# The recurrence's outputs computed with rows on partitions, the first batches of relative attention moved ahead, fetches sorted, and the keys' stack put before the cell update

**Profiler page.** How to read it: one execution, slowest core, us unless ns; L and a number is a source line. 1 busy time by engine, 2 the same in 40 slices (tenths; PEclk the granted TensorE clock), 3 DMA queues, 4 the chain that set the end, 5 groups by cost and what they waited for, 6 DMA issues and landing times. The chain is left out here.

```text
span 1268.4 us, 39928 instructions
## 1 busy us (share of the span) xinstructions
PE 1060.7 (84%) x11897; PEld 697.3 (55%) x11897; DVE 920.6 (73%) x3418; ACT 820.3 (65%) x1705; POOL 594.3 (47%) x954
## 2 busy tenths in 40 slices
PE   3788888865788988898967688988897659999998
PEld 1455555542455555555543466666665536666665
DVE  3799999954777777777722488898888557777764
ACT  2699999953667777777742688888886323333331
POOL 6899999912333333333312476777777600000000
PEclk9899999995889999999988899999998779999999
DMA  7200000002100000000001588888886340000000
GB/s 198 64 11 9 10 9 8 2 12 59 33 9 8 6 6 6 6 6 6 7 14 52 175 244 234 249 245 246 246 251 192 104 133 9 10 9 8 8 10 17
DMA packets 109870, 93.04 MB, mean 73 GB/s; under 512 B 9378, under 2 KB 107939, under 8 KB 109523
## 3 DMA queue, kind: packets, MB, share of 16 engines
q1 hardware_dynamic: 108722, 91.43, 24.7%
q10 hardware_dynamic: 1056, 0.48, 0.1%
HBM read 53.87 MB, written 38.01 MB: 72 GB/s over the span
## 5 line engine op out<-in xcount | busy, mean ns | idle before, releaser
L905 POOL TENSOR_TENSOR rr<-ms_eps,minus_half 128x32 f32<-128x32 f32 x31 | 168.7, 5443 | 13.4 <-DVE ms_eps L1120 12.8
L601 PE MATMUL psum<-identb,stacks 128*128 128x128 bf16 x1800 | 139.8, 226 | 28.7 <-DVE stacks L594 12.1
L601 PEld LDWEIGHTS psum<-identb,stacks 128*128 128x128 bf16 x1800 | 111.9, 101 | 60.0 <-issue 19.5
L1449 DVE CUSTOM_DVE_ANT_0 summed<-psum,pos_score 128x128 f32<-128x128 f32 x512 | 118.0, 286 | 34.3 <-DMA pos_score<-skew 12.5
L1256 DVE TENSOR_REDUCE rowmax<-psum 128x4 f32<-128x768 f32 x128 | 122.8, 959 | 21.4 <-PE psum L2243 20.2
L2033 ACT ACTIVATE pos_rows<-psum 128x512 f32<-128x512 f32 x72 | 43.0, 597 | 136.6 <-PE psum L2623 129.0
L2481 PE MATMUL psum<-consts,summed 128*128 128x128 f32 x512 | 84.9, 290 | 38.1 <-DVE summed L1455 37.8
L1921 ACT ACTIVATE probsT<-psum 128x512 f32<-128x512 f32 x128 | 76.8, 600 | 53.6 <-PE psum L696 30.2
L1455 DVE TENSOR_TENSOR summed<-summed,topmost 128x512 f32<-128x512 f32 x128 | 94.0, 734 | 4.4 <-issue 0.3
L2481 PEld LDWEIGHTS psum<-consts,summed 128*128 128x128 f32 x512 | 59.7, 146 | 62.1 <-DVE summed L1455 49.5
L2647 PEld LDWEIGHTS psum<-w_down,pos_rows 128*128 128x128 f32 x576 | 74.2, 191 | 35.4 <-issue 25.0
(11 more groups left out here) (339 smaller groups left out, 2803.5 us busy)
## 6 DMA issues: line engine op xcount, KB each, us to landing
skew<-pos_rows SPq DMA_DIRECT2D x128, 258.0 KB, 3.4
pos_score<-skew SPq DMA_DIRECT2D x128, 256.0 KB, 3.8
ctxT<-in_ctx_dram SPq DMA_DIRECT2D x1, 2048.0 KB, 8.1
yT<-in_ctx_dram SPq DMA_DIRECT2D x32, 64.0 KB, 1.8
ctxT<-in_ctx_dram SPq DMA_DIRECT2D x32, 64.0 KB, 1.8
out_dram<-X SPq DMA_DIRECT2D x8, 256.0 KB, 2.3
hidden<-in_x_dram SPq DMA_DIRECT2D x27, 64.0 KB, 1.7
pos_rows<-in_ctx_dram SPq DMA_DIRECT2D x25, 64.0 KB, 1.9
```

What stands on the lines that cost most here:

```text
L601: last = pe.transpose(turned[:, t, :], stacks[:, which, 2 * t:2 * t + 2, :].rearrange("s h k -> s (h k)"), identb[:, :])
L905: pool.tensor_tensor(out=rr[:, par, :], in0=ms_eps[:, :], in1=minus_half[:, :], op=ALU.pow).then_inc(A.rr, 1)
L1449: last = dve.tensor_tensor_reduce(summed[:, r % 2, p, :], P.score_bank[r % 2][:, p, :], pos_score[:, par, (r * PT + p) // SIDE, :, p % SID ...
```

**Timings so far.**

- median of 3 runs: 1267.5 us (1266.44 to 1267.74)
- the profiled execution's own time: 1270.13 us
- its span: 1268.4 us
- busy: TensorE / VectorE / ScalarE / GpSimd: 1060.7 / 920.6 / 820.3 / 594.3 us
- stretch 330 to 640 us (cross-attention loop), TensorE / VectorE busy: 274.01 / 231.38 us of 310
- stretch 672 to 712 us (outputs and first batches), TensorE / VectorE / ScalarE busy, granted clock: 26.60 / 8.80 / 16.17 us of 40, 0.86
- stretch 740 to 990 us (relative attention), TensorE / VectorE busy, DMA share: 215.79 / 219.53 us of 250, 0.81
- last residual of cross-attention (VectorE): starts at 657.19 us
- last cell update: starts at 666.12 us
- first quarter of position scores copied out of PSUM (ScalarE): starts at 697.20 us, takes 0.63 us
- first use of shifted position scores (VectorE): starts at 713.15 us, after a wait for their DMA

**Computes.**

```python
x = x + mla_attention(layernorm(x))
x = x + local_attention(layernorm(x), ctx_1024)        # cross-attention, window 64, 16 heads of 8
# a recurrence over the 32 batches; only the last cell enters the outputs
def step(c, xt):
    ft = sigmoid(xt @ wf.T + c @ uf.T + bf)
    it = sigmoid(xt @ wi.T + c @ ui.T + bi)
    gt = tanh(xt @ wc.T + c @ uc.T + bc)
    return ft * c + it * gt, None
c_final, _ = lax.scan(step, c0, layernorm(x))
x = x + tanh(einsum('tbi,oi->tbo', layernorm(x), wo) + c_final @ uo.T + bo)
x = x + relative_attention(layernorm(x))               # Transformer-XL style, with a relative shift
x = x + einsum('bsd,sod->bso', layernorm(x), ctx_1024[itok])   # one of 32 matrices for each of 128 positions
x = x + routed_experts(layernorm(x))
```

**Modification.** The recurrence's outputs now have the normalised rows as the stationary operand of the product, so that they come out with rows on partitions and the four transpositions of a group fall away. The cell's part, the same for all rows of all batches, is multiplied once and joined with the bias (now spread over the partitions by its load); VectorE adds it to each group before ScalarE's tanh. The first two groups' products are issued before the last cell is done. The work of relative attention's first batches is issued ahead of the later groups. The fetches into free places are sorted by when the places fall free, and released by four waits instead of one. In the cross-attention loop, `key_rest_of` goes ahead of `ln_stats`, and `key_stack` ahead of `cell`.

```diff
         EARLY = 103
-        AFTER_A = 8
         dead_rows = [wblk[:, :, :, :].rearrange("s a h d -> s (a h d)"), squares[:, :, :].rearrange("s h d -> s (h d)"),
-                     causal4[:, :, :].rearrange("s p k -> s (p k)").bitcast(F32), k3T[:, :, :].rearrange("s a k -> s (a k)"),
-                     kstack[:, :, :].rearrange("s a k -> s (a k)").bitcast(F32), v8[:, :, :, :].rearrange("s a b g -> s (a b g)"),
-                     probs[:, :, :, :].rearrange("s a p k -> s (a p k)"), qT[:, :, :, :].rearrange("k a t s -> k (a t s)").bitcast(F32),
-                     kn2[:, :, :].rearrange("s h d -> s (h d)"), key_rest[:, :], w_qx[:, :], w_cx[:, :],
-                     w_kvx[:, :, :, :].rearrange("d a b h -> d (a b h)")]
-        dead_places = [rows[:, i * D:(i + 1) * D] for rows, n in zip(dead_rows, (4, 2, 2, 4, 3, 3, 8, 8, 1, 1, 1, 1, 1)) for i in range(n)]
+                     causal4[:, :, :].rearrange("s p k -> s (p k)").bitcast(F32), kn2[:, :, :].rearrange("s h d -> s (h d)"),
+                     k3T[:, :, :].rearrange("s a k -> s (a k)"), key_rest[:, :], w_qx[:, :], w_kvx[:, :, :, :].rearrange("d a b h -> d (a b h)"),
+                     qT[:, :, :, :].rearrange("k a t s -> k (a t s)").bitcast(F32),
+                     probs[:, :, :, :].rearrange("s a p k -> s (a p k)"), v8[:, :, :, :].rearrange("s a b g -> s (a b g)"),
+                     kstack[:, :, :].rearrange("s a k -> s (a k)").bitcast(F32), w_cx[:, :]]
+        DEAD = (4, 2, 2, 1, 4, 1, 1, 1, 8, 8, 3, 3, 1)
+        AFTER_A, AFTER_POS, AFTER_KEYS, AFTER_QUERIES = [2 * NB + sum(DEAD[:k]) for k in (3, 4, 8, 9)]
...
-            for i in range(NB, 2 * NB + AFTER_A):
-                fetch(sp, i // 16, i % 16, chosen_layer(sp, i // 16, i % 16), E.early)
+            def fetch_early(places):
+                for i in places:
+                    fetch(sp, i // 16, i % 16, chosen_layer(sp, i // 16, i % 16), E.early)
+
+            fetch_early(range(NB, AFTER_A))
+            sp.wait_ge(P.split, SPLIT_STEPS)
+            fetch_early(range(AFTER_A, AFTER_POS))
             for i in range(NB):
                 sp.wait_ge(B.proj, i + 1)
-                fetch(sp, i // 16, i % 16, chosen_layer(sp, i // 16, i % 16), E.early)
+                fetch_early([i])
+            sp.wait_ge(B.ks, 4 * NB)
+            sp.wait_ge(B.vT_ps, NB)
+            fetch_early(range(AFTER_POS, AFTER_KEYS))
+            sp.wait_ge(B.s, NB * R)
+            fetch_early(range(AFTER_KEYS, AFTER_QUERIES))
             sp.wait_ge(B.x, NB)
-            for i in range(2 * NB + AFTER_A, EARLY):
-                fetch(sp, i // 16, i % 16, chosen_layer(sp, i // 16, i % 16), E.early)
+            fetch_early(range(AFTER_QUERIES, EARLY))
...
                         largest(b + 1, 1 - par, 3)
                         place_max(b + 1, 1 - par)
+                    if left >= 2:
+                        key_rest_of(b + 2, par)
                     if left >= 3:
                         ln_stats(dve, B, b + 3, b + 3)
                     if left >= 2:
-                        key_rest_of(b + 2, par)
+                        key_stack(b + 2, (four + 2) % 4)
                     if inside or b > 2:
                         cell(b - 3)
-                    if left >= 2:
-                        key_stack(b + 2, (four + 2) % 4)
                     if left >= 3:
                         ln_apply(dve, B, b + 3, b + 3)
                     if inside or b > 0:
...
             def recurrence():
+                def state_bias():
+                    dve.wait_ge(C.uo, 1)
+                    dve.wait_ge(C.cell, NB + 1)
+                    dve.tensor_tensor(fresh[:, :], C.step_bank[:, 0:D], bo_rows[:, :], ALU.add).then_inc(C.state, 1)
+
+                def add_state(g, par):
+                    wait(dve, C.z, g + 1)
+                    wait(dve, C.x, g - 1)
+                    wait(dve, C.state, 1)
+                    dve.tensor_tensor(hidden[:, par, :, :], C.z_bank[par].rearrange("s (b d) -> s b d", b=4),
+                                      fresh[:, :].unsqueeze(1).broadcast_to([S, 4, D]), ALU.add).then_inc(C.hz, 1)
+
                 def residual_h(g, par):
-                    wait(dve, C.hT_ps, g + 1)
-                    dve.tensor_tensor(X[:, at(4 * g, 4), :], X[:, at(4 * g, 4), :],
-                                      C.hT_bank[par].rearrange("s (b d) -> s b d", b=4), ALU.add).then_inc(C.x, 1)
-
-                return residual_h
-
-            residual_h = recurrence()
+                    wait(dve, C.h, g + 1)
+                    dve.tensor_tensor(X[:, 4 * g:4 * g + 4, :], X[:, 4 * g:4 * g + 4, :], hidden[:, par, :, :], ALU.add).then_inc(C.x, 1)
+
+                return state_bias, add_state, residual_h
+
+            state_bias, add_state, residual_h = recurrence()
...
+                state_bias()
+                add_state(0, 0)
+                add_state(1, 1)
+                residual_h(0, 0)
+                dve.wait_ge(C.x, 1)
+                p_stats(dve, P, 0, 0)
+                p_stats(dve, P, 1, 1)
+                residual_h(1, 1)
+                add_state(2, 0)
+                parts_of(0, Q)
+                add_state(3, 1)
+                parts_of(0, K)
+                residual_h(2, 0)
+                p_stats(dve, P, 2, 0)
+                add_state(4, 0)
+                residual_h(3, 1)
+                add_state(5, 1)
+                residual_h(4, 0)
+                add_state(6, 0)
+                residual_h(5, 1)
+                p_stats(dve, P, 3, 1)
+                add_state(7, 1)
+                residual_h(6, 0)
+                residual_h(7, 1)
                 dve.wait_ge(ld.f, LOADS_F)
                 dve.wait_ge(F.zeroed, 2)
                 dve.tensor_copy(spreadb[0:3 * EX, :, :], spread[:, :, :]).then_inc(F.cast, 1)
                 dve.memset(masked[:, :, EX:EX + PADS], -2.0).then_inc(F.pads, 1)
-                residual_h(0, 0)
-                residual_h(1, 1)
-                dve.wait_ge(C.x, 1)
-                p_stats(dve, P, 0, 0)
-                residual_h(2, 0)
-                residual_h(3, 1)
-                p_stats(dve, P, 1, 1)
-                parts_of(0)
-                residual_h(4, 0)
-                residual_h(5, 1)
-                p_stats(dve, P, 2, 0)
-                residual_h(6, 0)
-                residual_h(7, 1)
-                p_stats(dve, P, 3, 1)
                 dve.wait_ge(C.x, NB // 4)
+                dve.wait_ge(F.cast, 1)
                 add_max(0, 0, 0)
...
                 def squash(g, par):
-                    wait(act, C.z, g + 1)
-                    wait(act, C.hT_ps, g - 1)
-                    act.activation(hidden[:, par, :, :].rearrange("o b s -> o (b s)"), C.h_bank[par], ACT.Tanh,
-                                   bias=gate_bias[:, 3:4], scale=1.0).then_inc(C.h, 1)
+                    wait(act, C.hz, g + 1)
+                    act.activation(hidden[:, par, :, :].rearrange("s b d -> s (b d)"), hidden[:, par, :, :].rearrange("s b d -> s (b d)"),
+                                   ACT.Tanh).then_inc(C.h, 1)
...
                 squash(0, 0)
                 squash(1, 1)
                 save_xnT(act, P, 0, xnT[:, :], P.proj, 0)
+                stage(0, 0)
+                first_of(Q)
+                first_of(K)
                 squash(2, 0)
                 squash(3, 1)
-                stage(0, 0)
-                for which in (Q, K):
-                    wait(act, P.q, 1)
-                    wait(act, P.split, splits(0, which))
-                    first_part(act, which, operand_slots(which), staged[:, which, :, :], P.split)
                 save_xnT(act, P, 1, xnT[:, :], P.proj, 1)
+                act.wait_ge(C.z, 2)
+                save_qT(0, 0)
                 squash(4, 0)
-                squash(5, 1)
-                stage(1, 1)
-                act.wait_ge(C.x, 2)
-                save_qT(0, 0)
                 save_kT(0, 0)
                 save_rows(0, 0, 0)
-                squash(6, 0)
-                squash(7, 1)
+                stage(1, 1)
+                squash(5, 1)
                 save_rows(0, 0, 1)
                 save_rows(0, 0, 2)
+                squash(6, 0)
+                save_rows(0, 0, 3)
+                save_qT(1, 1)
+                squash(7, 1)
+                save_kT(1, 1)
+                save_rows(1, 1, 0)
+                save_rows(1, 1, 1)
                 save_xnT(act, P, 2, xnT[:, :], P.proj, 2)
-                save_rows(0, 0, 3)
                 stage(2, 2)
-                save_qT(1, 1)
-                save_kT(1, 1)
-                for r in range(R - 1):
-                    save_rows(1, 1, r)
+                save_rows(1, 1, 2)
...
                 state(NB - 2, C.last_banks[0])
+                wait(pe, B.mx, NB * R)
+                outputs(0, 0)
+                outputs(1, 1)
                 wait(pe, B.pb, 2 * NB)
                 turn_step(NB - 1, C.last_banks[1])
                 inputs(NB - 1, C.last_banks[1])
```

(119 more changed lines are left out.)

**Forecast.** VectorE's stretch between row maxima was taken to bound the loop's turn, SyncE's queue the start of relative attention. 1267.5 + 29 - 17 = 1279.5, taken as 1278 us since a few turns may absorb more; range 1251 to 1289.

**Effect.** New time over old: 1.0138, so slower.

The change made the kernel slower: 1285.43 us (median of 4 runs, 1282.58 to 1289.4) against 1267.42 us before (1266.44 to 1267.74), a ratio of 1.0138 with the 95% interval [1.0118, 1.0158]. The profiled execution has a span of 1284.1 us against 1268.4 us.

A forecast was written before the change was run, and what follows sets the result against it.

The forecast's parts named there:

- The loop grows because the stack waits for a cast behind the root: Cross-attention loop: VectorE idles about 1.2 us before the stack; 1.0 us more a turn, 29 us in all.
- Both moves cost, the stack's 0.85 us and the keys' rest's 0.34 us: Cross-attention loop: variance delayed 0.34 us, cell update's 0.85 us after the stack; 1.19 us more before the next maximum.
- The bridge: Last cell update to relative attention: 16 fetches fewer, 17.6 us earlier, of which 17 us counted as won.
- SyncE would still set the start: Start of relative attention: the first batches' new order keeps ahead of SyncE, so most of the 17.6 us is won.
- The rival named in the prediction: Cross-attention loop: slack hides VectorE's added wait, only the bridge counts, about 1251 us; chance of faster 0.27.

**Why the prediction was right in direction and range, and what it mis-sized.**

**The main cause of the slower kernel is the new order of VectorE's work in the cross-attention loop against an unchanged order on GpSimd.** In each turn of the loop (one batch) GpSimd computes a reciprocal root, released by VectorE's variance, and behind it the second cast of the keys' top, which the keys' stack needs. Before, the cell update (0.85 us) filled just that time. With the stack ahead of it, VectorE waits: 28.6 us of idle time before the stack in the stretch from 330 to 640 us, where it was 2.4 us. The stack's wait and the update behind it delay the next batch's first maximum, and TensorE's next scores wait for that: 19.0 us over the same stretch, where it was 0.9 us. Each turn takes 0.88 us more. With this order put back and all else of the change kept, the kernel took 1254.51 us instead of 1285.43; with this order as the only change it took 1296.37 us beside 1269.36. With GpSimd's cast put ahead of its root and VectorE's new order kept, it took 1250.86 us.

- **The loop grows because the stack waits for a cast behind the root: right.** The prediction put the wait at about 1.2 us and the turn's growth at 1.0 us, 29 us in all; measured were 28.6 / 27 = 1.06 us of wait on average, 0.88 us a turn, and 23.6 us in the stage. The root took 0.55 us on average in the kernel after, not the 0.69 us of the row that was used, and the three operations of the cell update took 0.73 us in one turn (483.59 to 484.32 us), not 0.85. The count of 29 turns included the first five, which grew by only 0.3 us together. Two turns were 1.3 to 1.4 us longer still (below).
- **Both moves cost, the stack's 0.85 us and the keys' rest's 0.34 us: right in order, somewhat high in size.** With only the stack moved the turn grew by 0.73 us and the kernel took 1286.65 us beside 1268.28; with only the keys' rest moved it grew by 0.19 us and the kernel took 1272.83 us.
- **The bridge (the stretch between cross-attention and relative attention) gives back 17 us: the size was near, the limit behind it was not.** From the last residual of cross-attention to the first use of shifted scores it took 40.0 us instead of 56.0, 16.0 us less. With 16 fetches moved ahead, SyncE's first write of position scores comes 18.1 us earlier, for a forecast of 17.6. The prediction said that SyncE would still set the start. For the first write it did: the rows were ready at 705.31 us, and the write went out at 712.69. For the first use it did not: VectorE waited 4.71 us for TensorE's first scores. Before, 3.27 us lay between the issue of the first shifted read and its use; by that, as an estimate, the read issued at 715.90 us would have served at 719.17, and the use came at 721.62. The sorted fetches did not do it alone: with them as the only change the way from the last residual to the first use shrank by only 2.4 us, and the kernel took 1264.85 us beside 1269.36. The new order of the first batches was not run without them.
- **Nothing forecast for what follows: missed, about 7 us.** The prediction's sum ended where relative attention starts. The first turns of relative attention added 3.2 us. GpSimd's split of the third batch into its parts starts at 720.95 us, 0.7 us before the first use of shifted scores, where it had started 8.3 us ahead of that use, and VectorE then waits 4.85 us for the scores (GpSimd before, GpSimd after, VectorE after):

```profile
704.81 0.51 POOL L568 CAST stacks<-staged 128x384 bf16<-128x384 f32 x1 [3.61 <-PE psum L601]
```

```profile
720.95 0.50 POOL L570 CAST stacks<-staged 128x384 bf16<-128x384 f32 x1 [8.36 <-ACT staged L1945]
```

```profile
732.27 0.29 DVE L1471 CUSTOM_DVE_ANT_0 summed<-psum,pos_score 128x128 f32<-128x128 f32 x1 [4.85 <-PE psum L2466]
```

TensorE's granted clock from 721 to 735 us was 0.58, against 0.81 in the 14 us that began the same stage before. The reordered start thus moved the third batch's work behind the first scores; how much of the 3.2 us is the order and how much the lower clock was not separated. All three kernels with the new bridge show it (3.2, 3.2 and 4.1 us), the four kernels with the old bridge and another change at most 0.9 us. Relative attention's later turns added 0.8 us. The last stage added 3.2 us more, and 3.4 us in the kernel with the loop's order put back, but 0.3 us in the one with the cast first; its cause was not tested and stays open. The medians' difference is 18.0 us, the spans' 15.7.
- **The total of 1278 us came near the measured 1285.43 partly by luck.** The loop and the bridge were forecast at 29 - 17 = 12 us together and measured 23.6 - 16.0 = 7.6 us. What was not forecast, about 7 us behind the bridge and 0.9 us ahead of the loop, went the other way.
- **The rival named in the prediction, that slack in the turn would hide the wait and leave 1251 us: refuted for this order.** With the wait gone the kernel took 1250.86 us (the cast first) or 1254.51 us (the loop's order put back). That the first comes so near the rival's time is partly luck: in its trace the loop was 7.0 us shorter than before, about half of it in the first turns, and the first turns of relative attention were 4.1 us longer.

On the index loads ahead of the first write: 25 of them fill the time from the last fetch's end at 692.47 us to 706.29 us before the change, (706.29 - 692.47) / 25 = 0.55 us each, an estimate, since the profile does not list the loads one by one. The Trainium skill, DMA: Bandwidth & Descriptors, "Latency and other measured facts", has a floor of about 600 ns for a `tensor_load`. If the loads of these indices are of that kind, which the profile does not name, the estimate lies slightly below it, and the measurement decides.

In the kernel after, TensorE's gap before the second quarter of scores comes back in every turn from 380 to 640 us, with 0.49 to 0.90 us. The Trainium skill, Perfetto Trace Analysis, "Identifying Performance Opportunities", says that the same gap repeating on the engine that should be saturated can mean too little SBUF or PSUM for the next tile. Here no buffer was short: with the same buffers, the exchange of two operations on GpSimd took these gaps from 19.0 to 2.7 us in all and the turn back to 10.33 to 10.65 us.

**What to carry to other kernels.**

Before an operation that waits for another engine is moved forward in an engine's order, ask what stands ahead of its input on the engine that makes it, and what now fills the wait. If the producer's order does not change too, the consumer arrives earlier only to wait, and the work that used to cover the wait is added behind it. And when a queue that sets a stage's start is freed, the next limit lies close behind: look at what else the first instruction of the stage waits for.

**What had not been expected of the hardware.**

In the kernel after, two turns of the loop took 12.85 and 12.81 us where their neighbours of the same place in the loop of four took 11.41 and 11.52. The granted clock from 520 to 530 us and from 540 to 550 us was 0.83, part of that time at the lower of the two levels of 1.2 and 2.4 GHz; in the kernel before it was 1.00 in both stretches. TensorE in the first of the two turns:

```profile
518.32 0.34 PE L2279 MATMUL psum<-kstack,qT 48*128 48x192 bf16 x4 [0.68 <-DVE kstack L1260]
...
520.75 0.34 PE L2279 MATMUL psum<-kstack,qT 48*128 48x192 bf16 x4 [0.79 <-DVE rowmax L1268]
521.02 1.62 PE L2330 MATMUL psum<-cell,uc 128*128 128x128 f32 x6
522.57 0.63 PE L2307 MATMUL psum<-hidden,kstack 64*64 64x512 bf16 x2
```

The six products of the state take 1.62 us there, right behind a pause of 0.79 us and 2.4 us after one of 0.68 us. But another turn of the same kernel has the same two pauses, and its six products take 0.94 us:

```profile
472.50 0.34 PE L2279 MATMUL psum<-kstack,qT 48*128 48x192 bf16 x4 [0.68 <-DVE kstack L1260]
...
474.92 0.34 PE L2279 MATMUL psum<-kstack,qT 48*128 48x192 bf16 x4 [0.79 <-DVE rowmax L1268]
475.19 0.94 PE L2330 MATMUL psum<-cell,uc 128*128 128x128 f32 x6
```

In the second long turn the pauses before the drop were shorter, 0.50 and 0.49 us. So the length of the two pauses does not decide it alone. Such turns came in every kernel whose stack waits: with the new order of the loop as the only change two (12.78 and 13.09 us), with only the stack moved two (12.64 and 12.90 us), and with only the keys' rest moved one (12.71 us). Past the first turns of the loop, the kernel before and the three others without that wait had none. In the kernel after the two turns cost about 2.7 us on top of the pauses. That the longer waits bring the clock down is what this count suggests; it was not tested by itself.
